# The first feed-forward layer's gelu as one ScalarE function out of PSUM, with its matmuls in a new order

## What was changed

Gelu becomes one ScalarE function that reads PSUM and writes ff_y, and the cubic, tanh and gate steps, ff_u, mb1_root, the doubling of gwide and the factor 0.5 at y1's eviction go away. Two steps "table" apply Gelu and Exp to one column each, at chosen places of ScalarE's order, so that the table loads happen there. y1(b) waits for u1's reads. The four m2 units stand together between u1(0) and u1(1), y1(0) stands before v1(3, 1) and xt2(0) before y1(1); beside is dealt out anew.

```diff
-CUBIC = 0.044715
...
     small("g1", (B - 2,), "a", wide)
+    step("table", (0,), "a")
...
     u1(0)
-    small("m2", (0,), "v", wide)
-    step("cubic", (0,))
+    for k in range(4):
+        small("m2", (k,), "v", wide)
     u1(1)
-    step("tanh", (0,), "a")
-    small("m2", (1,), "v", wide)
-    small("m2", (2,), "v", wide)
-    step("gate", (0,))
-    step("cubic", (1,))
-    small("m2", (3,), "v", wide)
-    step("tanh", (1,), "a")
-    small("v1", (3, 1), "v", wide)
     small("y1", (0,), "v", wide)
-    step("gate", (1,))
     u1(2)
     step("norm", (2, 0))
+    small("v1", (3, 1), "v", wide)
+    small("xt2", (0,), "a", wide)
     small("y1", (1,), "v", wide)
-    step("cubic", (2,))
-    small("xt2", (0,), "a", wide)
     small("q1", (0, 0), "a", wide)
     step("norm", (2, 1))
     small("q1", (0, 1), "a", wide)
-    step("tanh", (2,), "a")
     beside = [
-        [("gate", (2,), ""), ("u1", (3, 0), "a")],
-        [("u1", (3, 1), "a"), ("y1", (2,), "v")],
-        [("cubic", (3,), ""), ("norm", (2, 2), "")],
-        [("tanh", (3,), "A"), ("xt2", (1,), "a")],
-        [("gate", (3,), ""), ("xt2", (2,), "a")],
-        [("y1", (3,), "v"), ("k1", (1, 4), "a")],
-        [("k1", (1, 5), "a"), ("norm", (2, 3), ""), ("k1", (1, 6), "a")],
+        [("u1", (3, 0), "a")],
+        [("u1", (3, 1), "a"), ("xt2", (1,), "a"), ("table", (1,), "A")],
+        [("y1", (2,), "v")],
+        [("norm", (2, 2), ""), ("k1", (1, 4), "a")],
+        [("xt2", (2,), "a"), ("y1", (3,), "v")],
+        [("norm", (2, 3), ""), ("k1", (1, 5), "a"), ("k1", (1, 6), "a")],
         [("xt2", (3,), "a"), ("k1", (1, 7), "a")],
+        [],
     ]
...
             def y1(o, b):
                 if b == 0:
                     pe.wait_ge(sem("m2_read_v"), 4)
-                pe.wait_ge(sem("ffy_ready"), b + 1)
+                pe.wait_ge(sem("u1_read_a"), 2 * b + 2)
...
-                        nc.scalar.activation(ff_u[b][:, c * S:(c + 1) * S], of, ACT.Identity, bias=mb1[:, c, b:b + 1])
-
-                        ins = nc.scalar.activation(ff_y[b][:, c * S:(c + 1) * S], of, ACT.Square,
-                                                   bias=mb1_root[:, c, b:b + 1], scale=CUBIC ** 0.5)
+                        ins = nc.scalar.activation(ff_y[b][:, c * S:(c + 1) * S], of, ACT.Gelu_apprx_tanh,
+                                                   bias=mb1[:, c, b:b + 1])
                     ins.then_inc(sem("u1_read_a"), 1)
-                elif kind == "tanh":
-
-                    b = key[0]
-                    act.wait_ge(sem("cubic_ready"), b + 1)
-                    nc.scalar.activation(ff_y[b], ff_y[b], ACT.Tanh,
-                                         scale=0.7978845608028654).then_inc(sem("tanh_ready"), 1)
+                elif kind == "table":
+
+                    act.wait_ge(sem("table_cleared"), 1)
+                    n = key[0]
+                    nc.scalar.activation(table_row[:, n:n + 1], table_row[:, n:n + 1],
+                                         (ACT.Gelu_apprx_tanh, ACT.Exp)[n])
...
-            def cubic(b):
-
-                dve.wait_ge(sem("u1_read_a"), 2 * b + 2)
-                nc.vector.scalar_tensor_tensor(ff_y[b], ff_y[b], 1.0, ff_u[b], ALU.add, ALU.mult).then_inc(
-                    sem("cubic_ready"), 1)
-
-            def gate(b):
-
-                dve.wait_ge(sem("tanh_ready"), b + 1)
-                nc.vector.scalar_tensor_tensor(ff_y[b], ff_y[b], 1.0, ff_u[b], ALU.add, ALU.mult).then_inc(
-                    sem("ffy_ready"), 1)
...
-                    signal(nc.vector.scalar_tensor_tensor(
-                        xs[2][:, b * TB:(b + 1) * TB, :].rearrange("p t d -> p (t d)"), bank(o, slice(0, S)), 0.5,
-                        xb[1][:, b * TB:(b + 1) * TB, :].rearrange("p t d -> p (t d)"), ALU.mult, ALU.add), kind)
+                    signal(nc.vector.tensor_tensor(
+                        xs[2][:, b * TB:(b + 1) * TB, :].rearrange("p t d -> p (t d)"), bank(o, slice(0, S)),
+                        xb[1][:, b * TB:(b + 1) * TB, :].rearrange("p t d -> p (t d)"), ALU.add), kind)
```

More of the change, by code:

```diff
@@ L428, in xattn_ffn_kernel @@
         ct1 = [r_o[:, i * 2048:(i + 1) * 2048].rearrange("p (c s) -> p c s", c=H // 2) for i in range(2)]
-        ff_u = [r_o[:, b * 1024:(b + 1) * 1024] for b in range(B)]
         ff_y = [r_q[:, 4096 + b * 1024:4096 + (b + 1) * 1024] for b in range(B)]
@@ L480, in xattn_ffn_kernel @@
         mb1 = sb("mb1", [P, FC, B])
-        mb1_root = sb("mb1_root", [P, FC, B])
+        table_row = sb("table_row", [P, 2])
         key_sum = late_sb[:, PACK["w1"][1]:PACK["w1"][1] + 4 * S].rearrange("p (n j s) -> p n j s", n=2, j=2)
@@ L1171, in _ @@
                 sem("pick_max_ready"), 1)
+            nc.gpsimd.memset(table_row[:, :], 0.0).then_inc(sem("table_cleared"), 1)
             nc.gpsimd.memset(sums_c[:, :], 1.0).then_inc(sem("sums_c_cleared"), 1)
@@ L1362, in _ @@
                     normalise(*key)
[L1363 to L1366, removed]
                 elif kind == "route":
@@ L1450, in _ @@
                     then(ins)
-                    ins = nc.vector.tensor_scalar(gwide[:, :, :].rearrange("p b n -> p (b n)"),
-                                                  gwide[:, :, :].rearrange("p b n -> p (b n)"), 2.0, None, ALU.mult)
-                    then(ins)
                 elif kind == "mb":
                     signal(nc.vector.tensor_tensor(mb1[:, :, :], bank(o, slice(0, FC * B)).rearrange(
-                        "p (c b) -> p c b", c=FC), pk("b1").unsqueeze(2).to_broadcast([P, FC, B]), ALU.add), "mb_sum")
-                    dve.wait_ge(sem("mb_sum_read_v"), 1)
-                    signal(nc.vector.tensor_scalar(mb1_root[:, :, :], mb1[:, :, :], CUBIC ** 0.5, None, ALU.mult), kind)
+                        "p (c b) -> p c b", c=FC), pk("b1").unsqueeze(2).to_broadcast([P, FC, B]), ALU.add), kind)
                 elif kind == "m1":
```

## The computation

```python
def _L0_ffn_ref(hidden_states, gate_w1, gate_b1, gate_w2, gate_b2, W1, b1, W2, b2, TW1, Tb1, TW2, Tb2):
    x = hidden_states                                   # layernorm of x, (4, 256, 128)
    h = jax.nn.relu(jnp.einsum('bsh,oh->bso', x, gate_w1) + gate_b1)
    g = (jnp.einsum('bso,eo->bse', h, gate_w2) + gate_b2).mean(axis=1)
    mW1 = W1 + jnp.einsum('be,efh->bfh', g, TW1)        # F = 512
    mb1 = b1 + g @ Tb1
    mW2 = W2 + jnp.einsum('be,ehf->bhf', g, TW2)
    mb2 = b2 + g @ Tb2
    u = jax.nn.gelu(jnp.einsum('bsh,bfh->bsf', x, mW1) + mb1[:, None, :])   # tanh form
    return jnp.einsum('bsf,bhf->bsh', u, mW2) + mb2[:, None, :]
...
x = x + _L0_xattn_ref(_layernorm(x), ctx_1024, ctx_1024, ...)
x = x + _L0_ffn_ref(_layernorm(x), ...)
x = x + _L1_xattn_ref(_layernorm(x), ctx_1024, ctx_1024, ...)   # 16 heads of 64, 256 + 128 keys
x = x + _L1_ffn_ref(_layernorm(x), ...)
```

## Where the time went without the edit

| | |
|---|---|
| median of 3 runs | 378.65 us (373.93 to 378.86) |
| the profiled execution's own time | 380.25 us |
| its span | 378.1 us |
| mean granted clock of TensorE | 0.968 |
| TensorE busy | 339.8 us (90%) |
| VectorE busy | 246.0 us (65%) |
| ScalarE busy | 165.6 us (44%) |
| GpSimd busy | 125.6 us (33%) |
| chain that ended last | PE 61%, DVE 30%, issue 6% |

### One profiled run, no edit

How to read it: one execution, slowest core, us unless ns; L and a number is a source line. 1 busy time by engine, 2 the same in 40 slices (tenths; PEclk the granted TensorE clock), 3 DMA queues, 4 the chain that set the end, 5 groups by cost and what they waited for, 6 DMA issues and landing times.

```text
span 378.1 us, 7303 instructions
## 1 busy us (share of the span) xinstructions
PE 339.8 (90%) x2770; PEld 217.9 (58%) x2770; DVE 246.0 (65%) x448; ACT 165.6 (44%) x276; POOL 125.6 (33%) x151
## 2 busy tenths in 40 slices
PE   8989888899999888797999997989897996999995
PEld 4555444455578775355666666655456653765664
DVE  2898797954543747965444446486576579736965
ACT  3255555467423536343555563544362343243302
POOL 7811010101010022112565555482253354464210
PEclk9999999999999989798999999998898999999999
DMA  5994100020200000010000050000130003000200
GB/s 173 409 418 131 43 0 3 2 57 2 55 3 0 2 0 0 3 55 2 0 2 2 3 113 3 2 0 3 51 64 2 0 5 83 3 0 5 85 15 14
DMA packets 9521, 17.13 MB, mean 45 GB/s; under 512 B 2064, under 2 KB 7312, under 8 KB 8592
## 3 DMA queue, kind: packets, MB, share of 16 engines
q1 hardware_dynamic: 9488, 16.67, 13.8%
HBM read 15.50 MB, written 1.11 MB: 44 GB/s over the span
## 4 chain that ended last, share of the span: by engine, by line
PE 61%; DVE 30%; issue 6%; ACT 1%; POOL 1%; DMA 0%; SPq 0%; DVEq 0%; POOLq 0%
PE psum L614 59%; DVE nm L1400 6%; DVE neg_max L1487 4%; DVE r_ko L1528 3%; DVE rden L1514 3%; DVE rden L1421 1%; DVE xn L1267 1%; DVE r_q L1294 1%; DVE r_v L1438 1%; DVE r_q L1298 1%; DVE stats L1255 1%; PE psum L636 1%; DVE r_q L1317 1%; DVE r_p L1470 1%; DVE r_q L1280 0%
## 5 line engine op out<-in xcount | busy, mean ns | idle before, releaser
L1487 DVE TENSOR_REDUCE neg_max<-psum 128x2 f32<-128x768 f32 x64 | 60.3, 957 | 50.2 <-PE psum L614 50.2
L1072 ACT ACTIVATE r_p<-psum 128x1536 f32<-128x1536 f32 x32 | 46.4, 1451 | 49.2 <-PE psum L614 49.2
L1225 POOL TENSOR_TENSOR late_sb<-r_p 128x512 f32<-128x512 f32 x31 | 40.3, 1299 | 83.0 <-ACT r_p L1072 78.5
L614 PE MATMUL psum<-r_p,r_v 128*32 128x256 f32 (+1 forms) x512 | 51.9, 392 | 3.0 <-DVE r_ko L1515 3.0
L614 PE MATMUL psum<-r_q,r_ko 64*128 64x256 f32 x384 | 48.0, 384 | 0.0
L1143 POOL TENSOR_SCALAR veps<-mv 128x2 f32<-128x2 f32 x16 | 5.2, 322 | 124.9 <-DVE mv L1258 124.7
L1400 DVE TENSOR_REDUCE nm<-psum 128x2 f32<-128x512 f32 x64 | 39.5, 683 | 4.1 <-PE psum L614 4.1
L1226 POOL TENSOR_TENSOR late_sb<-late_sb,r_p 128x512 f32<-128x512 f32 x31 | 40.4, 1303 | 2.4
L1004 ACT ACTIVATE r_p<-psum 128x1024 f32<-128x1024 f32 x32 | 31.0, 1021 | 18.7 <-PE psum L614 18.7
L614 PEld LDWEIGHTS psum<-r_q,r_ko 64*128 64x128 f32 x384 | 34.9, 190 | 7.1
L614 PEld LDWEIGHTS psum<-r_p,r_v 128*32 128x32 f32 (+1 forms) x512 | 22.9, 123 | 26.9 <-issue 11.4
(11 more groups left out here) (155 smaller groups left out, 554.9 us busy)
## 6 DMA issues: line engine op xcount, KB each, us to landing
r_q<-in_tw SPq DMA_DIRECT2D x4, 1024.0 KB, 15.9
r_q<-inverse_rows SPq DMA_DIRECT2D x4, 512.0 KB, 5.8
late_sb<-in_late SPq DMA_DIRECT2D x1, 1484.0 KB, 10.2
r_ko<-in_mem_k SPq DMA_DIRECT2D x4, 256.0 KB, 4.0
rows_sb<-in_rows SPq DMA_DIRECT2D x1, 836.0 KB, 7.0
r_q<-inverse_rows SPq DMA_DIRECT2D x2, 384.0 KB, 4.5
r_w<-in_wv SPq DMA_DIRECT2D x1, 512.0 KB, 11.0
r_w<-in_wk SPq DMA_DIRECT2D x1, 512.0 KB, 15.5
```

The costliest lines, as they stand in the source:

```text
L614: return nc.tensor.matmul(o, w, m, start=start, stop=stop, skip_group_check=True)
L1072: nc.scalar.activation(p1[:, at:at + 2].rearrange("p n k s -> p n (k s)"), scores1, ACT.Exp, scale=float(DK1) ** -0.5).then_inc(sem("s1_re ...
L1225: then(nc.gpsimd.tensor_tensor(to, p1[:, n:n + 2, 0, :], p1[:, n:n + 2, 1, :], ALU.add))
L1487: signal(nc.vector.tensor_reduce(neg_max1[:, b % 2, qt, :, c], psum[:, o:o + 2, 0:keys], AX.X, ALU.max, negate=True), kind)
```

## On the chip

Faster: a run takes 1.0% less time than it did.

The changed kernel took 372.85 us (median of 6 runs, 370.50 to 374.09), the kernel before beside it 380.22 us (373.93 to 381.97). Three of the six runs of the kernel before were slow ones, over 1.5% above its fastest, as was the execution that its trace shows (380.25 us, mean clock 0.968); the ratio leaves the slow runs out and is 0.9897, 95% interval 0.9848 to 0.9945. That is about 1% faster, clear of the noise, and about 4 us.

The account below looks back on a forecast made before the run. TensorE was taken to bound the kernel nearly everywhere, with waits ahead of the second attention. Gains of 1.6 + 3.7 + 1.5 = 6.8 us took 378.65 us to 371.9 us, range 367 to 376.

Parts of the forecast that it names:

- The two terms of the sum: Second attention: 1.6 us gained up to its first reduction, then 3.7 us of passes and 1.5 us of slow clock.
- The ScalarE part is off the path.: ScalarE: removed u1 reads and tanh passes, and two added table loads, one of 1.28 us, counted as nothing in the sum.
- The way to slower that I named: Table loads before needed evictions, slow clock and two normalisations: 9.2 us, giving 381.1 us; slower by over 2% had chance 0.03.
- The first y1 starts some 2.2 us earlier: Second feed-forward product: first matmul starts 2.2 us earlier; 1.6 us of that is left at the second normalisation.
- the m2 evictions: VectorE's queue before the first y1: with m2 first, its fourth eviction ends near 128.5 us instead of 131.35 us.
- The reductions lose three passes: a1 reductions, 144.22 us to the cast at 168.38 us: three VectorE passes go, 3.7 us, plus 1.5 us of slow clock.
- The steady stretch behind it only shifts.: Behind the a1 reductions: TensorE's stretch moves earlier by 6.8 us, its length unchanged.
- the end is TensorE's nearly everywhere: Whole kernel: TensorE work sets the end nearly everywhere; ahead of the second attention TensorE also waits.
- The named cost of a switch: ScalarE table switch, from the Trainium skill: about 1.28 us for a load and about 1.38 us more for a drain.

## Looking back

### Why the forecast total came near, and its parts did not

**The outcome and its main cause.** The kernel became about 1% faster (ratio 0.9897) because VectorE no longer makes eight passes of 1.22 us for gelu between the first feed-forward product (u1) and the second (y1). With the one-function gelu alone, all units in their old order, the time was 0.9883 of the kernel before, and the stretch from the first feed-forward matmul to the second attention's first score matmul fell from 53.81 to 45.63 us in the traces; with the new order alone and the old arithmetic the ratio was 1.0063 and the stretch 53.40 us. With eight VectorE passes of the same size, whose results nothing reads, put back beside the one-function gelu, 4.62 of the 8.18 us came back (50.25 us). The changed kernel kept only 5.06 of the 8.18 us, since one of its two table loads stood in TensorE's way. Moved behind the eviction that it had delayed, and behind the y1 unit after it, the same load gave back 2.81 us (stretch 45.94 us, ratio 0.9857). Of the 8.18 us, 3.84 us are TensorE's waits and 4.34 us its busy time at a lower clock; the second part may differ between executions. The ratios of the kernels with the one-function gelu and no full passes put back (0.9857 to 0.9897) lie within each other's intervals, so the times show the 1% and only the traces its parts.

**The total, 371.9 us with a range of 367 to 376.** Measured 372.85 us. That agrees better than it deserves, and part of it is luck: the forecast gain was 6.8 us, or 1.8% of 378.65, and the ratio gives 1.03%, about 4 us. The traces have 5.06 us in the stretch. The two terms of the sum were wrong in opposite ways: up to the first reduction 1.6 us were forecast and 4.33 us measured, behind it 5.2 us were forecast and 0.65 us measured, and the last 0.08 us lie behind the cast.

**"The ScalarE part is off the path."** This is the step that failed. It put the two added table loads at nothing. For the removed reads and tanh passes the trace of the kernel before bears it out, as none of TensorE's waits there is on one of them, though no run took them out alone; for what was added it is wrong. The second load ran for 1.28 us ahead of the eviction of a query projection; the next feed-forward product was to be written to the same PSUM bank; TensorE waited 1.49 us and then ran at a mean clock of 0.66 from 146.4 to 150.4 us, eight matmuls in 1.90 instead of 1.06 us. The way to slower that I named, a load between TensorE and an eviction it needs, was this, with a price of 1.28 us and 2 us of slow clock for each load. Measured, by moving that load: 1.28 us of waits and 1.53 us of slow clock, and for one of the loads only. The same way to slower had 2.6 us for two normalisations just ahead of their transposes; TensorE waited 0.84 us for normalised rows in the stretch, against 0.21 us before. I priced it as a rival when the order of units in the diff and the kernel's ring of banks would have decided it.

**The first y1 starts some 2.2 us earlier, of which 1.6 us is left at the first reduction of the second attention.** Undersized. It started 2.81 us earlier counted from the first u1 (10.68 against 13.49 us), and the first reduction came 4.33 us earlier (21.93 against 26.26 us). For keeping only 1.6 us of the gain the prediction gave no reason. Three things between the two were not in my sum. In the trace of the kernel before the first y1 ran at a mean clock of 0.73 (131.4 to 137.4 us), in that of the changed one at 1.00. Its second y1 waited 0.79 us for a gate pass of its own. And a GpSimd step of the normalisation took 1.03 us beside a VectorE pass and 0.22 us without one. The last two go away with the passes. That the clock fell because of the wait ahead of it is not shown: with the unread passes put back TensorE waited as long there (1.77 against 1.79 us) and the clock stayed at 1.00.

**The reason that I gave for it, the m2 evictions (the mixed second weights, for which y1 waits) first in VectorE's queue.** Half right, and of no use further on. The fourth m2 eviction ended at 128.29 us, near the 128.5 us of the forecast. With m2's units where they were and the passes gone, the first y1 started 12.00 us after the first u1: 1.49 of the 2.81 us are the passes, and the new order brought the other 1.32 us. But the first reduction then came after 21.42 us, no later than in the changed kernel (21.93 us), so what the order gained at y1 was lost before the reductions. With the unread passes in VectorE's queue the first y1 was back at 13.47 us.

**The reductions lose three passes, 3.7 us, and 1.5 us of slow clock.** The mechanism was there, and the load took most of it back. First reduction to the cast behind the last: 24.16 us before, 23.51 us in the changed kernel, 20.71 us with the load moved, 20.82 us in the old order. So the term was worth 3.45 us, not 5.2, once nothing stood in the way.

**"The steady stretch behind it only shifts."** It holds within what the clock does there: 206.33 us before, 204.85 us after, and 201.8 to 208.3 us over the other kernels, whose work there is the same, at mean clocks of 0.99 to 0.96. These few microseconds are as large as the whole effect, and no run ties them to the change. That the end is TensorE's nearly everywhere was said too strongly: VectorE has 30% of the chain that ended last in the kernel before.

**The named cost of a switch.** The Trainium skill (ScalarE: Activation LUTs, "What ACT_TABLE_LOAD costs") gives 1.28 us for the load and about 1.38 us more for a drain. The trace agrees on the load (1.28 us) and differs on the rest: the load that TensorE waited for began 0.02 us after the transpose read's end (144.50 us), and the next instruction 0.01 us after the load's end (145.80 us). Here the measurement decides, and a switch between two instructions that were ready cost 1.28 us, with 0.20 us for the column that called it.

### What to carry to other kernels

Folding elementwise passes into the function that empties PSUM pays by what it takes out of a busy engine's queue, here more than half of an 8 us gain in the trace, and not by the number of handoffs: three for each batch, of one column each, cost 0.05 us. When a one-off cost such as a table load is placed by hand, list what stands behind it on its engine and who waits for those banks: moving the load behind one eviction was worth 2.8 us here, and left alone both loads ran in idle time ahead of their functions' last operands. After an edit in one stretch, measure that stretch between two fixed instructions in the trace, since the rest of the span can move by as much through the clock, and tell the waits in it from the busy time.

### What the runs showed of the hardware that was not expected

- A table load need not wait for the last operand of the function it serves. With no placed steps it ran at 119.71 us for a gelu that started at 121.62 us, and at 163.78 us for an exponential at 168.25 us. The first one did stand behind the waits that the program has ahead of the gelu: ScalarE had been idle for 9.12 us.
- The gelu set served the Identity, Copy and Relu reads between the two loads: three loads in all were made. One gelu of 128x256 out of PSUM took 471 ns, an Identity with a bias 472 to 476 ns.
- A VectorE pass can lengthen a small GpSimd instruction. The 128x2 step of the normalisation took 1.03 us beside a pass of 1.19 us over 128x1024 elements, twice in the kernel before and twice with the unread passes, and 0.21 to 0.23 us at the 14 other places of each trace.
- A wait of TensorE can be paid twice, but need not be. In the stretch the same matmuls took 40.05 to 40.09 us where the clock stayed at 1.00, 41.58 us with the wait behind the table load, and 44.43 us in the kernel before. Yet after two waits of the same length, 1.79 and 1.77 us, the clock was 0.73 in one kernel and 1.00 in the other.
